# First attention: the products for the row maxima issued as pairs of units on different rows of the array

### What is the reference?

```python
# q: 16 batches x 64 queries; k, v: 1601 rows of the batch's context; 16 heads of width 8
attn = jnp.einsum('bhqd,bhkd->bhqk', q, k) * scale
attn = jax.nn.softmax(attn, axis=-1)          # max over the 1601 keys is subtracted
out = jnp.einsum('bhqk,bhkd->bhqd', attn, v)
x = x + out.transpose(0, 2, 1, 3).reshape(B, T_q, Q_DIM) @ Wo.T
```

### What was edited?

The order of the units is changed so that two neighbours have the same jp and n and differ in hp: one uses array rows 0 to 63, the other rows 64 to 127. The twelve units of slots 0 to 8 now stand two by two in slots 0, 2, 3, 5, 6 and 8. TensorE waits only ahead of the first unit of a pair, and until all units before it are reduced, so that the pair has all four banks.

```diff
-UNITS = [(jp, hp, n) for jp in range(2) for hp in range(2) for n in range(4)]
+UNITS = [(jp, hp, n) for jp in range(2) for n in range(4) for hp in range(2)]
 NU = len(UNITS)
 OWN = {11: 2, 12: 2}
 NOWN = sum(OWN.values())
+PAIR_SLOTS = (0, 2, 3, 5, 6, 8)
 MAXSLOTS = 9
@@
-    rest = NU - NOWN
-    return range(NOWN + rest * c // MAXSLOTS, NOWN + rest * (c + 1) // MAXSLOTS) if c < MAXSLOTS else range(0)
+    if c not in PAIR_SLOTS:
+        return range(0)
+    first = NOWN + 2 * PAIR_SLOTS.index(c)
+    return range(first, first + 2)
@@
-                if b > 0 or i >= 2:
-                    pe.wait_ge(mx_red, NU * b + i - 1)
+                if i % 2 == 0 and (b > 0 or i >= 2):
+                    pe.wait_ge(mx_red, NU * b + i)
                 for r in range(2):
                     for half in range(2):
                         own = slice(32 * (2 * hp + r), 32 * (2 * hp + r) + 32)
```

### What did one profiled run look like?

How to read it: one execution, slowest core, us unless ns; L and a number is a source line. 1 busy time by engine, 2 the same in 40 slices (tenths; PEclk the granted TensorE clock), 3 DMA queues, 4 the chain that set the end, 5 groups by cost and what they waited for, 6 DMA issues and landing times. The chain is left out here.

```text
span 1078.1 us, 24051 instructions
## 1 busy us (share of the span) xinstructions
PE 828.6 (77%) x9741; PEld 522.6 (48%) x9744; DVE 698.9 (65%) x1081; ACT 533.1 (49%) x886; POOL 315.8 (29%) x367
## 2 busy tenths in 40 slices
PE   4579999999999999969785715355669879645697
PEld 1236666656656565532364301113528658423486
DVE  4467777777777777644366459898753343455996
ACT  2237667676666767722300039795625335233343
POOL 5765544444444541000640012223300000000910
PEclk9559999999999999966965755555569989866698
DMA  7322323322322112000000067000000000032000
GB/s 218 94 70 71 86 73 85 82 73 71 93 72 71 48 48 48 3 1 0 1 2 1 0 162 203 0 0 1 0 0 2 1 2 2 1 132 105 1 2 21
DMA packets 17824, 52.39 MB, mean 49 GB/s; under 512 B 4667, under 2 KB 7355, under 8 KB 17083
## 3 DMA queue, kind: packets, MB, share of 16 engines
q1 hardware_dynamic: 17723, 50.95, 17.4%
HBM read 30.70 MB, written 0.52 MB: 29 GB/s over the span
## 5 line engine op out<-in xcount | busy, mean ns | idle before, releaser
L447 DVE TENSOR_REDUCE MP<-PS 128x2 f32<-128x800 f32 (+1 forms) x256 | 244.0, 989 | 105.4 <-PE PS L303 104.7
L405 ACT ACTIVATE PB<-PS 128x512 f32<-128x512 f32 (+1 forms) x416 | 225.6, 594 | 126.7 <-PE PS L270 126.0
L270 PE MATMUL PS<-QD,KX 128*128 128x256 f16 (+1 forms) x832 | 131.8, 277 | 2.0 <-ACT PB L405 0.6
L284 PE MATMUL PS<-PB,VX 128*32 128x192 f32 (+1 forms) x1664 | 110.5, 338 | 0.7 <-ACT PB L405 0.7
L303 PE MATMUL PS<-KX,QC 32*64 32x400 f16 (+1 forms) x1024 | 83.4, 362 | 13.5 <-DVE MP L447 8.6
L519 POOL CAST K<-KF 128x512 f16<-128x512 f32 x64 | 33.1, 518 | 182.2 <-ACT KF L413 181.6
L1078 POOL PARTITION_ALL_REDUCE gall<-gmax x6 | 2.1, 358 | 271.4 <-DVE gmax L1071 188.2
L270 PEld LDWEIGHTS PS<-QD,KX 128*128 128x128 f16 (+1 forms) x832 | 65.4, 99 | 31.6 <-ACT PB L405 8.3
L1149 DVE TENSOR_REDUCE AM<-VS (+1 forms) x32 | 58.2, 1820 | 8.8 <-ACT VS L1220 8.0
L1213 ACT CAST Q<-QI 96x1089 bf16<-96x1089 int8 (+1 forms) x32 | 35.0, 1100 | 56.3 <-DVE QI L1144 55.3
L521 POOL TENSOR_TENSOR K<-KF,K 128x512 f16<-128x512 f32 x64 | 60.6, 947 | 5.1
(11 more groups left out here) (312 smaller groups left out, 1743.6 us busy)
## 6 DMA issues: line engine op xcount, KB each, us to landing
KX<-K SPq DMA_DIRECT2D x192, 100.1 KB, 2.4
CT<-in_ctxT SPq DMA_DIRECT2D x16, 600.4 KB, 4.4
VS<-in_ctxT SPq DMA_DIRECT2D x16, 600.4 KB, 5.0
W<-in_W1T SPq DMA_DIRECT2D x1, 2048.0 KB, 9.8
W<-in_W2T SPq DMA_DIRECT2D x1, 2048.0 KB, 13.3
pack_early<-in_pack_early SPq DMA_DIRECT2D x1, 1613.5 KB
raw<-in_pack_raw SPq DMA_DIRECT2D x1, 1152.0 KB, 12.0
lists<-in_lists SPq DMA_DIRECT2D x1, 1024.0 KB, 4.6
```

Source lines behind the costliest of these rows:

```text
L270: last = nc.tensor.matmul(PS[0:rows_of(c), 4 + half, 256 * (j % 2):256 * (j % 2) + 256], KX[b % 3][:, j, c * P:c * P + rows_of(c)], QD[b % ...
L284: nc.tensor.matmul(PO[32 * j:32 * j + 32, 0:192], VX[b % 3][0:kv, at:at + 32], pb[0:kv, 256 * j:256 * j + 192], start=(c == 0), stop=(c == ...
L405: nc.scalar.activation(PB[(b2 + c) % 3][0:kv, BANK * half:BANK * half + BANK], PS[0:kv, 4 + half, :], ACT.Exp, scale=scale).then_inc(exp_d ...
L447: nc.vector.tensor_reduce(k.MP[:, 4 * jp + 2 * hp:4 * jp + 2 * hp + 2, n], PS[:, 2 * (i % 2):2 * (i % 2) + 2, 0:KPIECES4[n][1]], AX.X, ALU ...
```

### How long did it take before?

| what | value |
|---|---|
| time, median of three | 1080.01 us (1079.73 to 1080.28) |
| the profiled execution | 1079.87 us, span in the records 1078.1 us |
| busy: TensorE, its weight loads | 828.6 us (77%), 522.6 us (48%) |
| busy: VectorE, ScalarE, GpSimd | 698.9 us (65%), 533.1 us (49%), 315.8 us (29%) |
| reduction of the units (L447) | 256 instructions, 244.0 us busy, 989 ns each |
| products of the units (L303) | 1024 instructions, 83.4 us busy, 362 ns each |

### Faster or slower?

New time over old: 1.0021, so close to no change.

The changed kernel takes 1081.39 us (median of 17 runs, 1079.75 to 1085.64) against 1079.73 us for the kernel before in the same rounds (17 runs): ratio 1.0021, 95% interval 1.0011 to 1.0031. Measured once more, beside 23 runs of before, the ratio was 1.0009 (0.9992 to 1.0026). So the change costs nothing or about 0.2%; it brings nothing.

The account below looks back on a forecast made before the run. TensorE was taken to set the pace through the first attention. Per step, 1.65 us saved against 1.69 us of new waits gave +0.04 us, 0.6 us over sixteen batches: 1081 us, range 1075 to 1090.

Parts of the forecast that it names:

- 1.65 us saved: TensorE, each step: 0.8 us from five existing pairs at 0.17 us each, plus 0.85 us from three lone groups that disappear.
- 1.69 us of new waits: Each step: 0.86 us at slots 2 to 3, 0.28 at slot 6, 0.4 at slots 8, 11/12 and 0, 0.1 to 0.2 at slot 4.
- eight products on eight parts of the array take what four take: TensorE's pairs: eight products should need four's 0.36 us instead of 0.53, saving 0.17 us at each of five pairs.
- that case with 1089 us: Eight products do not overlap: saving falls to 0.4 us a step, about 0.9 us of waits stay; strongest way to slower.
- a group standing alone costs TensorE 0.28 us: Three lone groups disappear, each saving about 0.28 us before the values product, 0.85 us a step.
- pairs would stand 2.36 us apart: Least distance of pairs: reduction starts 0.41 us after the products, takes 1.89 us for two, signal some 0.06 us.
- 0.86 and 0.28 us: New waits: 0.86 us between slots 2 and 3, 1.50 us apart with the saving; 0.28 us at slot 6.
- At slot 8: The saving at slot 8 is lost because the reduction is waited for there; part of a 0.4 us term.
- between slots 11 and 12: TensorE already waits 0.48 us for VectorE here, so the saving is lost in every other step; part of 0.4 us.
- Two small terms: Slot 0 behind the final step, within a 0.4 us term; slot 4, 0.1 to 0.2 us lost to ScalarE's copy.
- the multiplication by sixteen: What a step adds or takes counts nearly whole, once per batch: +0.04 us a step makes 0.6 us over sixteen.
- The faster side: Waits 0.35 us a step shorter than counted, since VectorE is free earlier: 1075 us; faster by over 0.2% had chance 0.34.

### Why was the prediction right, and where a term was off?

The main cause: the change makes TensorE's share of the maxima 27.1 us shorter (828.6 to 801.5 us busy) and makes TensorE wait 27.0 us longer for VectorE, which reduces the same 256 units at the same 0.99 us each and must now finish two before TensorE may go on; pairs therefore stand 2.36 us apart where TensorE could be ready sooner. With VectorE reducing only half of each unit's columns, the changed kernel came out 16.5 us ahead of the old one halved in the same way (1048.49 against 1064.96 us): the wait for VectorE is shown to be what holds the gain, and ScalarE is not. The change moved the units to other slots and made the wait coarser at once; no run has the new slots with a wait for one unit at a time, so what each of the two costs is not shown.

Forecast were 1081 us, from 1.65 us saved and 1.69 us of new waits in each of sixteen steps; measured were 1081.39 us and a ratio of 1.0021 (1.0011 to 1.0031). Point by point:

- That eight products on eight parts of the array take what four take was right: 0.38 us, against 0.36 for four and 0.53 for eight in pairs on the same rows. With the order of units put back alone the kernel took 1092.95 us, so without the overlap the new slots cost 1.1%. The forecast had named that case with 1089 us (by its own terms, 0.9 less 0.4 us a step, 1088), which was too low.
- The Trainium skill says in "TensorEngine Tiling (Array Packing)", section "PSUM Bottleneck", that tiling speeds up TensorE but not the emptying of PSUM, which may then be the limit. The trace agrees: VectorE's 0.99 us for a unit did not change.
- That a group standing alone costs TensorE 0.28 us was right: slot 4, which lost its group, from scores to scores, went from 2.08 us (255.20 to 257.28) to 1.79 (254.59 to 256.38).
- That pairs would stand 2.36 us apart was right to the hundredth at slots 2 to 3 and 5 to 6. The waits were forecast as 0.86 and 0.28 us; the trace lists 0.78 and 0.20 us of idle, and counted from where the products could have started (0.12 and 0.15 us behind the start of the last product ahead, as before) they are 0.85 and 0.27 us. At slot 8 the saving went into the wait for the maxima, 0.36 us before and 0.52 after, as forecast; between slots 11 and 12 it was lost as forecast, in the steps without final products (2.73 us from the products of slot 11 to the values product behind those of slot 12, then 2.74).
- Two small terms were mis-sized. Slot 0 behind a step that ends with the final products of a group of batches (every second step) was given about 0.1 us of wait a step and slot 4 0.1 to 0.2 us for ScalarE's copy; slot 0 lost 0.03 us in such a step (1.19 to 1.22 us from scores to products), and slot 4 nothing. A full step thus became 0.06 us shorter instead of 0.04 longer. The two big sums were both too high: in two full steps TensorE's busy time fell from 48.50 to 45.61 us, 1.45 us a step against 1.65 forecast (whose five pairs at 0.17 us make 0.85 and not 0.8), and its waits for VectorE grew from 1.2 to 3.9 us, 1.35 us a step against 1.69. That the errors nearly cancel is luck.
- The step that failed is the multiplication by sixteen, that is, taking every batch as a full step. Three batches lie where the pipeline is not full, and there the pair wait is larger: about 2.1 us at the first batch, at half clock and without scores (21.43 to 23.54 us from the first product to the transpose), and 1.6 us in the last step, without projections (18.43 to 20.02). With the old slots and waits for batches 0, 1 and 15 alone the time fell by 2.8 us, to 1079.32 us, 0.9999 of before (0.9985 to 1.0014). Of the 3.7 us lost at the two ends the full steps won back about 0.7, and more came back behind the start: from that first transpose to the absolute maximum of a later context (at 117 us) the kernel before took 51.6 us, the changed one 49.4 and 50.7 us in its two traces. TensorE's granted clock rose 12.8 us behind the transpose before, and 7.8 and 10.7 us behind it in these two, which goes with the times; that the change causes the earlier rise is not shown. So the total was met closer than its parts, by luck.
- The faster side was named as waits shorter than counted. A way there was in the diff itself: the new order of units alone, with the old slots and a wait for one unit at a time, took 1076.14 us, 0.9964 of before (0.9948 to 0.998). There a single unit behind a pair needs only the first of the two reduced.

What is left open: whether the remainder against before is nothing, 0.1 or 0.2% (measured a second time, the ratio was 1.0009, 0.9992 to 1.0026). Runs of one kernel spread over 6 to 9 us (1079.75 to 1085.64 and 1077.22 to 1086.57), more than the difference.

### What carries over to other kernels?

Before a producer is made faster, write down how soon its buffers come back: start of the reader after the product, the reader's time for all that must be emptied, and the signal; groups cannot follow each other faster than that sum. A wait that asks for all buffers of a group makes this time as long as the whole group needs, so try the overlap of the products with the release of buffers as fine as it was: here that form, in the old slots, was the one that gained (1076.14 us). Count the first and the last steps of a pipeline apart, since the work that hides a wait in a full step is missing there.

### What did the hardware show that was not expected?

Eight products of 32 rows by 64 columns, on four row groups and into four banks, took 0.38 us together, against 0.36 us for four. The forecast had counted on that; beyond it, these lines show no sign of a limit in writing four banks at once.

TensorE's granted clock went from half (1.2 GHz) to full (2.4 GHz) at 75.2, 77.6 or 78.6 us in three traces, two of them of the same kernel (75.2 and 77.6), and between 72.3 and 81.7 us in the traces of the other kernels. Before the rise in these three TensorE had been busy between 0.86 and 1.73 us in the stretch from 65 to 70 us and 3.4 to 4.95 us in the next five. The recurrent layer behind the attention took from 99.7 to 102.2 us in eight traces, with the same instructions; between two of them the mean clock of the same ten-microsecond stretches differs too (0.50 against 0.60 in the first, 0.62 against 0.53 in the ninth). A single pair of traces can thus hide or make up a difference of 0.2%.
